# Last group's softmax division on VectorE, expert numbers loaded in mid-tile, and values stored in contiguous rows

## The diff under test

Three parts. The values come as one contiguous row of 512 numbers for each partition, and the stationary operand picks its 64 columns from two such rows (ones, values) with a step of 16 numbers. In the last group, VectorE takes reciprocals of the denominators on the 32 partitions where the matmul put them, multiplies, and adds the residual; no transfer is left in it, and the tile of inverses is single. The expert numbers of the next tile are loaded by TensorE after the second block of the current one, without the semaphore increment ahead of the load. SyncE's row loads are written out instead of looped, with the store of the last group but one ahead of the third four.

```diff
-        vt = carve(0, 2 * KC * 2 * 3 * HD).rearrange("p (g c k n) -> p g c k n", g=2, c=KC, k=2)
+        vt = carve(0, 5 * VROW).rearrange("p (s n) -> p s n", s=5)
-        rden = carve(0, 2 * L).rearrange("p (s q) -> p s q", s=2)
+        rden = carve(0, L)
 def collect_den(sp, g, par, p):
-            if not ok(g):
+            if not ok(g) or isinstance(g, int) and g == GROUPS - 1:
 def spread_inverses(sp, g, par):
+            wait(sp, ratio_done, g)
 def load_v(g, par):
-                for p in range(2):
-                    sp.dma_start(
-                        vt[:, par, :, :, p * 2 * HD:(p * 2 + 1) * HD].rearrange("p c k n -> p (c k) n"),
-                        ctx_v[bass.ds(g, 1), p].rearrange("a p c n -> (a p) c n")).then_inc(v_in[par], 16)
+                sp.dma_start(vt[:, 1 + 2 * par],
+                             ctx_v[bass.ds(g, 1)].rearrange("a p n -> (a p) n")).then_inc(v_in[par], 16)
+            def values_and_ones(pr, e, c):
+                rows = vt[:, 1 + 2 * pr.par - pr.p:3 + 2 * pr.par - pr.p].rearrange(
+                    "p s (d m) -> p (s d) m", d=HD)
+                return rows[:, :, GH * c + pr.j(e)]
 def values(pr, half):
                         mm = pe.matmul(pv_ps[64 * e:64 * e + 64, :],
-                                       vt[:, pr.par, 2 * half + c, e, HD * pr.p:HD * pr.p + 2 * HD],
+                                       values_and_ones(pr, e, 2 * half + c),
 def load_experts(eng, regs, tile):
-            settle(eng)
 def load_scales(tile):
+                settle(sp)
                 load_experts(sp, sp_regs, tile)
 # SyncE, second block
-            collect_den(sp, GROUPS - 1, 1, 1)
             body_rows(0)
...
-            spread_inverses(sp, GROUPS - 1, 1)
-            with sp.Fori(1, GROUPS // 4 - 1) as i:
-                body_rows(i)
+            body_rows(1)
             put_y(sp, GROUPS - 2)
+            body_rows(2)
 # TensorE, tiles
                     turn_slots(Tile(i, k + 1))
-                    if Tile(i, k + 1).exists:
-                        load_experts(pe, pe_regs, Tile(i, k + 1))
                     await_up(Tile(i, k))
                     for b in range(TB):
                         up(Tile(i, k), b)
                         if b == 0:
                             await_down(Tile(i, k - 2))
                         down(Tile(i, k - 2), b)
+                        if b == 1 and Tile(i, k + 1).exists:
+                            load_experts(pe, pe_regs, Tile(i, k + 1))
 # VectorE, second block
+            def invert_last(q, src):
+                dve.reciprocal(rden[HD * q:HD * q + HD], src).then_inc(last_inverse, 1)
+            def ratio_last(q, src, n):
+                dve.wait_ge(last_inverse, n)
+                rows = slice(HD * q, HD * q + HD)
+                dve.tensor_tensor(att[rows, 1], src, rden[rows], ALU.mult).then_inc(last_ratio, 1)
+            for q in (0, 2):
+                invert_last(q, att[HD * (q + 1):HD * (q + 2), 1])
             stats2(dve, GROUPS - 2, 0)
...
-            invert(dve, GROUPS - 1)
+            for k, q in enumerate((0, 2)):
+                ratio_last(q, att[HD * q:HD * q + HD, 1], 1 + k)
+            dve.wait_ge(att_evac, 2 * GROUPS)
+            for q in (1, 3):
+                invert_last(q, odd[HD * (q - 1):HD * q])
+            for k, q in enumerate((1, 3)):
+                ratio_last(q, odd[HD * q:HD * q + HD], 3 + k)
+            dve.wait_ge(last_ratio, 4)
+            dve.wait_ge(xres_in, 16 * GROUPS)
+            dve.tensor_tensor(att[:, 1], att[:, 1], xres[:, 1], ALU.add).then_inc(x2_done, 1)
 # GpSimd, second block
-            residual(pool, GROUPS - 1, 1)
```

More of the change, by code:

```diff
@@ L51 @@
 LN_EPS, RMS_EPS = 1e-5, 1e-6
-ARENA = 19480
+ARENA = 19496
 EXPO = 0x7F800000
@@ L59 @@
 YROW = L + 4
+VROW = HD * KC * GH
 C_TRI, C_ROWP = 0, P
@@ L249, in build @@
         ratio_done = sem("ratio_done")
+        last_inverse = sem("last_inverse")
+        last_ratio = sem("last_ratio")
         odd_moved = sem("odd_moved")
@@ L377, in spread_inverses @@
             wait(sp, inv_out, 32 * g + 32)
-            sp.dma_start(rden[:, par, :], bass.AP(inv_d.tensor, 0, [[L, GH], [0, HD], [1, L]]))\
+            wait(sp, ratio_done, g)
+            sp.dma_start(rden, bass.AP(inv_d.tensor, 0, [[L, GH], [0, HD], [1, L]]))\
                 .then_inc(rden_in, 16)
@@ L426, in residual @@
             wait(pool, rden_in, 16 * g + 16)
-            pool.tensor_tensor(att[:, par], att[:, par], rden[:, par], ALU.mult).then_inc(ratio_done, 1)
+            pool.tensor_tensor(att[:, par], att[:, par], rden, ALU.mult).then_inc(ratio_done, 1)
             wait(pool, ratio_done, g + 1)
@@ L597, in values @@
                 if half == 0 and pr.p == 0:
-                    wait(pe, v_in[pr.par], 32 * pr.turn + 32)
+                    wait(pe, v_in[pr.par], 16 * pr.turn + 16)
                 if half == 0:
@@ L603, in values @@
                     for e in range(2):
-                        mm = pe.matmul(pv_ps[64 * e:64 * e + 64, :],
-                                       vt[:, pr.par, 2 * half + c, e, HD * pr.p:HD * pr.p + 2 * HD],
+                        mm = pe.matmul(pv_ps[64 * e:64 * e + 64, :], values_and_ones(pr, e, 2 * half + c),
                                        pt[:, 2 * half + e, c, :],
@@ L917, in _ @@
             pool.memset(ytile[:, L + 2:YROW], 0.0)
-            pool.memset(vt[:, :, :, :, HD:2 * HD], 1.0).then_inc(setup_pool, 1)
+            pool.memset(vt[:, 0:5:2], 1.0).then_inc(setup_pool, 1)
             pool.wait_ge(setup_pool, 1)
@@ L1312, in step @@
                 dve.wait_ge(ffn_step, n[0])
+            def invert_last(q, src):
[4 more added lines that the diff above has]
+                dve.tensor_tensor(att[rows, 1], src, rden[rows], ALU.mult).then_inc(last_ratio, 1)
+            dve.wait_ge(ratio_done, GROUPS - 1)
+            dve.wait_ge(att_evac, 2 * GROUPS - 1)
+            for q in (0, 2):
+                invert_last(q, att[HD * (q + 1):HD * (q + 2), 1])
             stats2(dve, GROUPS - 2, 0)
@@ L1576, in lay_out @@
         "ctx_k": ctx.reshape(GROUPS, P, L),
-        "ctx_v": ctx.reshape(GROUPS, 2, 2, HD, KC, P).transpose(0, 2, 5, 4, 1, 3).reshape(
-            GROUPS, 2, P, KC * 2, HD),
+        "ctx_v": ctx.reshape(GROUPS, GH, HD, KC, P).transpose(0, 4, 2, 3, 1).reshape(
+            GROUPS, P, HD * KC * GH),
         "klen": a["itok_B_779_1933"],
```

## The computation

```python
# ctx is both keys and values; 64 heads of 32 channels
attn = softmax(SCALE * log(k_length) * (q_h.T @ k_h))       # per head, q = layernorm(x)
x = x + attn @ v_h
xf = layernorm(x);  xn = rmsnorm(xf) * norm_weight
tile_sig = sign(sum(sign(up_w), axis=1))                    # 64 tiles
cluster_idx = argmax(xn @ sign(mean of 8 tile_sig).T)       # 8 clusters
tile_idx = cluster_idx * 8 + argmax(xn @ tile_sig of the cluster)
hidden = relu((xn @ sign(up_w[tile_idx]).T) * up_scale[tile_idx])
out = (hidden @ sign(down_w[tile_idx])) * down_scale * output_scale
x = x + xf + out
```

## Where the time went without the edit

| what | value |
|---|---|
| time, median of three | 623.67 us (615.03, 623.67, 623.75) |
| profiled execution | 616.32 us, span 614.5 us |
| granted TensorE clock, mean | 0.927 of full speed |
| busy: TensorE, VectorE, ScalarE, GpSimd | 455.0, 428.8, 330.3, 260.1 us |
| DMA packets, and those under 512 bytes | 87,753 and 47,436 |
| value transfers | 32 of 128 KB, 6.2 us to landing (median) |
| stretches: attention, scores and routing, slots, tiles | to about 391, to about 433, to about 460, to the end |

### Its profile

How to read it: one execution, slowest core, us unless ns; L and a number is a source line. 1 busy time by engine, 2 the same in 40 slices (tenths; PEclk the granted TensorE clock), 3 DMA queues, 4 the chain that set the end, 5 groups by cost and what they waited for, 6 DMA issues and landing times. The chain is left out here.

```text
span 614.5 us, 11108 instructions
## 1 busy us (share of the span) xinstructions
PE 455.0 (74%) x2311; PEld 188.5 (31%) x2328; DVE 428.8 (70%) x964; ACT 330.3 (54%) x469; POOL 260.1 (42%) x448
## 2 busy tenths in 40 slices
PE   1398778888888887877797897588357877777781
PEld 0022222222222222222222222187244444444450
DVE  4557697978977887867876866149636676776772
ACT  0057566675774765756665667356334444444440
POOL 8202234443452552453433433423234555556542
PEclk9999898998998998989898999889658899999997
DMA  4933786697589579679669554488633444433221
GB/s 143 161 96 121 170 191 175 164 225 189 152 196 211 147 178 216 149 171 211 153 158 182 147 140 131 153 266 297 194 106 104 137 141 137 129 113 98 68 60 28
DMA packets 87753, 95.39 MB, mean 155 GB/s; under 512 B 47436, under 2 KB 60044, under 8 KB 87728
## 3 DMA queue, kind: packets, MB, share of 16 engines
q1 hardware_dynamic: 73392, 53.11, 37.0%
q10 hardware_dynamic: 9216, 33.56, 18.9%
q0 software_dynamic: 5120, 8.44, 4.5%
HBM read 75.79 MB, written 12.88 MB: 144 GB/s over the span
## 5 line engine op out<-in xcount | busy, mean ns | idle before, releaser
L790 DVE TENSOR_REDUCE mx<-sq_ps 128x1 f32<-128x512 f32 x256 | 164.0, 683 | 65.0 <-PE sq_ps L555 63.2
L672 ACT ACTIVATE arena<-st_ps,expscale 128x1024 f32<-128x1024 f32 x128 | 140.0, 1112 | 16.3 <-PE st_ps L589 14.9
L604 PE MATMUL pv_ps<-arena 128*64 128x512 f32 x512 | 135.2, 653 | 1.0 <-ACT arena L672 1.0
L555 PE MATMUL sq_ps<-arena 96*128 96x512 f16 x256 | 90.5, 411 | 40.4 <-DMA arena<-arena 20.5
L589 PE MATMUL st_ps<-arena 100*128 100x512 f16 x256 | 83.6, 411 | 16.9 <-ACT arena L664 15.5
L664 ACT ACTIVATE arena<-mt_ps 4x1024 f16<-4x1024 f32 x32 | 32.5, 1017 | 112.0 <-PE mt_ps L575 112.0
L1191 PE MATMUL sq_ps<-w_dn,arena 128*128 x240 | 75.3, 396 | 5.0 <-issue 3.3
L1179 PE MATMUL st_ps<-arena,w_up 128*128 128x64 f16 x512 | 48.9, 200 | 23.4 <-issue 22.7
L427 POOL TENSOR_TENSOR arena<-arena 128x512 f32<-128x512 f32 x16 | 20.3, 1270 | 92.4 <-DMA arena<-inv_d 92.4
L1179 PEld LDWEIGHTS st_ps<-arena,w_up 128*128 x512 | 40.5, 100 | 58.0 <-issue 34.2
L604 PEld LDWEIGHTS pv_ps<-arena 128*64 128x64 f32 x512 | 33.8, 149 | 71.2 <-issue 60.7
(11 more groups left out here) (150 smaller groups left out, 591.6 us busy)
## 6 DMA issues: line engine op xcount, KB each, us to landing
arena<-in_up_h ACTq DMA_DIRECT2D x32, 512.0 KB, 3.7
arena<-in_dn_h ACTq DMA_DIRECT2D x32, 512.0 KB, 6.1
arena<-arena SPq DMA_DIRECT2D x96, 128.0 KB, 5.9
arena<-in_x SPq DMA_DIRECT2D x32, 256.0 KB, 6.7
arena<-sctab SPq DMA_DIRECT2D x128, 64.0 KB
ytab<-arena SPq DMA_DIRECT2D x16, 258.0 KB, 6.8
arena<-in_ctx_k SPq DMA_DIRECT2D x16, 256.0 KB, 8.6
arena<-in_ctx_v SPq DMA_DIRECT2D x32, 128.0 KB, 6.2
```

The source lines that it names most:

```text
L555: pe.matmul(sq_ps[:, t, :], qst[0:96, pr.par, pr.p, e, q:q + P], kst[0:96, pr.par, pr.p, e, :], start=True, stop=True).then_inc(sq_done, 1)
L604: mm = pe.matmul(pv_ps[64 * e:64 * e + 64, :], vt[:, pr.par, 2 * half + c, e, HD * pr.p:HD * pr.p + 2 * HD], pt[:, 2 * half + e, c, :], st ...
L672: act.activation(pt[:, 2 * half + e], st_ps[:, 2 * e:2 * e + 2, :], ACT.Exp, scale=expscale[:, bass.ds(GH * pr.g + pr.j(e), 1)]).then_inc( ...
L790: dve.tensor_reduce(mx[:, pr.slot, e, c:c + 1], sq_ps[:, t, :], AX.X, ALU.max, negate=True).then_inc(max_done, 1)
```

## Forecast, written ahead of the run

Bounds: attention's TensorE-VectorE-ScalarE loop to about 391 us, then VectorE's copies and routing, from about 460 us expert tiles at 4.6 us each. From about 619 us, -6 +5 +3 -4 = -2 gave 617 us, range 602 to 630.

## Timing with the edit

Run time went down by 0.76%.

The changed kernel took 615.65 us (median of 20 runs, 611.12 to 622.13), the one before 621.5 us (median of 20, 615.03 to 626.23): a ratio of 0.9924, interval 0.9898 to 0.9951, so some 4.7 us or 0.8% faster. The ratios and their intervals leave out the slow runs, here those over 1.5% above the fastest of their kernel, while the medians count all runs. The profiled executions differ by far less (615.88 and 616.32 us), because the one before was among its fastest. Executions of the kernel before range over 11 us, so a stage has to be compared over several traces.

What follows compares the result with a forecast made beforehand.

Steps and rivals of the forecast that it cites:

- The base of 619 us: Whole kernel: starting time taken between the earlier runs at 615 and 623.7 us, to which the terms were added.
- the sum, -2 us: Whole kernel: -6 +5 +3 -4 us, taking about 619 us to 617 us.
- The expert numbers: Expert tiles: TensorE's 22.7 us idle before up matmuls partly hidden by queued matmuls, GpSimd near its pace; 4 us gain.
- Values by larger runs: Attention: one 256 KB transfer in 2 KB runs brings stacks earlier; 6 us gained of 20.5 us score-matmul idle.
- Values by a step of 64 bytes: Attention value matmuls: half a weight load (149 ns) more, exposed at the first of each of 64 calls; 5 us loss.
- The strongest way to lose: Value matmuls: stepped weight loads take four times as long, exposed in 64 calls; +29 us, about 645 us; slower overall 0.22.
- The last group on VectorE: Last attention group: four reciprocals, 3 us each, plus 3.5 us products and sum; first routing some 3 us later, +3.

Runs made afterwards that it cites:

- packed columns: Values-only kernel (kernel before with only the contiguous values), but with 64 neighbouring columns as stationary operand, so wrong numerators: 622.02 us, ratio 0.9991 to the kernel before.

## Looking back

### Why the prediction came out as it did

The kernel became 0.8% faster, 4.7 us by the ratio of 0.9924, because TensorE loads the next tile's expert numbers in the middle of a tile instead of at its head. There is one scatter of results a tile, and the mean distance between scatters, over 16 tiles in the middle, fell from 4.62 to 4.47 us, which over 32 tiles would make 4.8 us. That change alone gave 616.8 us against 622.4 (ratio 0.9959, interval 0.9913 to 1.0005) and the same 4.47 us; with it taken out of the changed kernel the ratio was 0.9994 (0.9955 to 1.0033) and the distance 4.62 us. The forecast was 617 us with 602 to 630 around it, and 615.65 us was measured. That nearness is in part luck. The base of 619 us was 2.5 us below the median of 20 runs, 621.5, and the sum, -2 us, was of the right sign and short by 2.7 us. Of its four terms (-6 and +5 for the values, +3 for the last group, -4 for the expert numbers) only the last shows in the runs. The other three came to nothing that could be measured, and two of them nearly cancelled.

**The expert numbers: 4 us of gain, with GpSimd close to its own pace.** Right in size. The reason given, that queued matmuls hide the load in mid-tile, held only in part. TensorE still idles 0.70 us there on the mean (17.6 us in 25 waits), where it idled 0.85 us at the head (22.0 us in 26). These 0.15 us a tile are as much as the mean distance between scatters lost. Those are the tiles from 475 us on; over all tiles its idle time before the up matmuls fell by 2.5 us of 22.7, and by 1.1 with the load alone moved, where that before the down matmuls fell from 5.0 to 3.8 (1.0 in the changed kernel). The change also left out a semaphore increment ahead of the load. With only that left out and the load at the head, the mean distance was 4.60 us, so the place does most of it; the share of the increment is not settled. The limit by GpSimd was real: with no loads in the loop at all the 22.7 us of idle fell to nothing, but TensorE then waited 29.4 us for gathered rows (8.2 before), the mean distance between scatters stayed at 4.47 us, and the kernel took 613.4 us. Before the change 6 of its 32 scatters followed straight on its own copy, with no loads in the loop 18. GpSimd was not the only limit, either: with its row number copy taken by VectorE it waited instead for ScalarE's and VectorE's parts of the result, and the mean distance was 4.51 us.

**Values by larger runs: 6 us of gain from earlier stacks.** This step failed. The stacks are the packed operands of the score matmuls, which SyncE assembles by transfers. The packets fell from 87,753 to 56,285, but the score matmuls waited 24.2 us for the stacks, where the traces with the old values have 20.5 to 25.6; with this part alone the ratio was 0.9982 (0.9943 to 1.0022). The wait was real, but the traces do not tie it to the small packets. SyncE did issue its transfers sooner, by some 5 us a group, and then stood waiting for VectorE's reciprocals of the denominators, which it needs before it gets to the stacks: 78.9 us in all after, 10.3 before. The stacks were issued 5.8 us behind that reciprocal, and 5.7 before. No run moved the reciprocals, so this is read from the traces and not shown by an experiment.

**Values by a step of 64 bytes: 5 us of loss from longer weight loads.** Half right: the loads grew from 149 to 203 ns on the mean, 54 ns and a third where the forecast took half. The Trainium skill, in "SBUF — State Buffer", section "Door 1: The DMA port swizzle", says that each access that crosses to a new 16-byte line pays a penalty; the traces agree in kind, since with packed columns the median load went back from 200 to 137 ns. But it cost nothing that could be measured: packed, the kernel took 622.02 us, and 622.35 with the step. The loads are far shorter than the value matmuls of 592 ns ahead of them, and TensorE's idle time ahead of those was 0.9 us in all with the step and 1.6 packed. The strongest way to lose that the forecast named, a load four times as long and worth 29 us, did not happen: the longest was 227 ns. (The time given for it, about 645 us, was off by its own terms too: 29 us in place of the 5 makes 641 us.)

**The last group on VectorE: 3 us of loss.** The duration was near and the later routing came, the loss did not. A reciprocal of 512 elements took 3.36 us where 3 us had been worked out from one of 16. The Trainium skill, in "VectorE: DVE Perf Modes", section "First, the fixed hardware budget", calls the reciprocal an iterative divide with a repeat count of 8; the trace agrees in kind, as a product of the same 512 elements took 0.71 us. The four of them put off the first routing, which came 4.1 us later after the block's start than in the one trace of before. Alone, this part had a ratio of 1.0004 (0.9969 to 1.0039). Six other traces with the old division routed first at 17.7 to 19.1 us, not 16.5, so about half of the 4.1 us comes from an unusually quick trace. The first gather came at 55.9 to 59.1 us with the new division and 53.7 to 61.5 us with the old, and the length of this stretch goes with the clock granted to TensorE in it: with the old division from 53.7 us at 0.81 of full speed to 61.5 us at 0.64, with the new one 55.9 and 57.9 us at 0.73. So the later routing was made up before the gather; where in the stretch was not isolated.

### What to carry to other kernels

When an engine's sequencer has to fetch registers, try the fetch in the middle of queued work (here it left 0.70 us idle instead of 0.85), and check with the load left out how much of the idle time is there to be won: here 22.7 us of idle were worth 8 us by the medians, because another engine's loop lay only 0.15 us a tile behind. A wait for a transfer is no proof that fewer or larger packets shorten it: look first at what the issuing queue waits for ahead of that transfer. A longer weight load need not cost time while the matmuls before it last longer. Where neighbouring distances in a loop are unequal, take the pace from a mean over whole rounds; here the medians (4.67 and 4.41 us) made the gain a tile look like 0.26 us where it was 0.15. Before a term of a few microseconds is read from one trace, see how much the same stretch varies over other traces of kernels that do not differ in it.

### What the runs showed of the hardware

- The time of an execution went with its mean granted TensorE clock: of the kernel before, one of 615.96 us had 0.924 of full speed, and one of 624.98 us had 0.904. The differences of this case are smaller than that.
- The stretch from the second block to the first gather took 53.7 to 61.5 us over ten traces, whatever the part changed, at mean granted clocks from 0.81 down to 0.64 of full speed. In the trace of before, the clock's lowest slice, 5 tenths, comes right behind it, at 445 to 461 us.
- Around a register load of four numbers TensorE stood idle 0.70 us in mid-tile, 0.79 us at the tile's head without the increment ahead of it, and 0.85 us with it (means; 0.71 us in two other traces in mid-tile, 0.84 to 0.87 in four others at the head).
- A float32 weight load of 64 columns took 137 ns (median) from neighbouring columns and 200 ns at a step of 64 bytes.
- VectorE's reciprocal took 3.36 us for 512 elements on 32 partitions and 0.25 us for 16 on 128: 6.3 ns for each further element.
- Issuing two value transfers of 128 KB in runs of 128 bytes took SyncE 2.91 us, and the transfer behind them 3.44 us; one of 256 KB in runs of 2 KB took 0.34 us, and the one behind it 0.60 us.
